# A graph-attention layer whose edge softmax moves into the loop that sums the edges

## The chip, the core and the metric

One Trainium2 chip, one of its cores. The time is device microseconds of one launch. The kernel before took 3630.11 us in the median of 3 runs (3616.59 to 3639.66).

## What is computed

6250 nodes with 512 features, 100000 edges sorted by destination, padded to 49 node tiles of 128 and 784 edge tiles of 128 (`NT`, `ET`).

```python
xn = layernorm(x)
el = ((xn @ W_src + b_src) * attn_l).sum_per_head()        # 8 heads, one number each
er = ((xn @ W_dst + b_dst) * attn_r).sum_per_head()
v  = xn @ W_val + b_val                                    # 512 wide
e  = leaky_relu(el[src] + er[dst], 0.2)
p  = exp(e - segment_max(e, dst)[dst])
rst = segment_sum(v[src] * p, dst) / segment_sum(p, dst)
x  = x + rst + linear_attention_mix(xn)                    # q, k features, kv product, output matrix
x  = x + mixture_of_experts(layernorm(x))                  # 8 experts, top 2
```

The destinations are skewed: the first node tiles have many edges, the last few.

## The kernel before

The five engines run programs of their own, ordered by semaphores; each queue is served in order. Loops are written with `turns` (some rounds unrolled, the rest a loop over registers). In order of time:

- **Tables and weights.** VectorE folds the attention vectors into `wlr` and computes tables for 832 *steps* (`ST` = 784 + 48). A step is one edge tile seen by one node tile; an edge tile that straddles two node tiles is stepped twice. `k_tab` gives the edge tile of a step, `d_tab` its node tile, `turn_tab` is not zero where a node tile ends.
- **Score pass** (`scores`): for each node tile load x, normalize, transpose, multiply by `wlr`; `el` goes to `el_table` in DRAM.
- **Projections** (`proj`): load x again, split into high and low parts, and multiply by the value and by the query and key weights, 24 products a tile; `v_table` to DRAM, query features kept in SBUF. Meanwhile GpSimd gathers `el[src]` for all 784 edge tiles with one indirect DMA each (L587), no wait between the 16 of a group.
- **Mix**, 49 tiles, its chain on VectorE.
- **Expansion of er** (`expand`, `er_of`, `keep_er`): 104 groups of 8 steps. One-hot rows in bf16 (L1080), transposed on TensorE (L1474), product with the three bf16 parts of er (L1340), a running sum that joins straddled tiles (L1066, L1075), stored by ScalarE (L743).
- **Segment maximum and exponential** over all edges at once (L1092 to L1170): forward and backward scans over 6272 columns.
- **Edge loop** (L601 on GpSimd, L1175 on VectorE, L1521 on TensorE, L778 on ScalarE). For each step GpSimd gathers 128 rows of 512 values (L608), having waited for VectorE to free that slot of 16; VectorE makes one-hot rows for 4 steps at a time (L1178), copies the tile's `p` behind the values (L1184) and multiplies them by it (L1186); TensorE adds one-hot times (values, p), twice 260 columns, into two PSUM banks (L1527). It reads `turn_tab` four steps at a time (L1523). At a turn it closes the sum with zero matmuls, waits until ScalarE has copied it out and opens the next; ScalarE does nothing in other steps. The expert weights load under this loop on SP's queue.
- **Join** (divide by the denominators, add, normalize, route), **experts** (105 tiles), **combination** (two gathered rows for each token, three pairs of buffers).

Runtime values come into an engine's registers through `looked_up` (L408), one load instruction of several registers from a table in SBUF:

Of the kernel before, what the change touches and what calls it, by code (L numbers as in the profile page):

```python
# [7 lines left out]
F32 = mybir.dt.float32  # L14
F32R = mybir.dt.float32r
I32 = mybir.dt.int32
U16 = mybir.dt.uint16
U32 = mybir.dt.uint32
# [14 lines left out]
CH = 16  # L33
CJ = -(-E // (P * CH))
ET = CH * CJ
EP = ET * P
CL = CJ * P
ST = ET + NT - 1
BIG = 1.0e30
# [3 lines left out]
U = 16  # L43
G = 8
HALF = (D + H) // 2
V = 4
SG = ST // G
# [8 lines left out]
assert NT % RG == 0 and XT <= P and XT - (TOP * NP) // P <= SPARE and ROWS < 2 ** 16 and XT % 4 == 1  # L56
assert NT % 4 == 1 and ST % U == 0 and SG % 2 == 0 and U % (2 * V) == 0 and NT % 2 == 1

SEMAPHORES = (
    "dst_scan_in", "dst_stepped", "el_idx", "el_in0", "el_in1", "el_kept", "el_stored",  # L60
    "ends_stepped", "ends_tp", "er_carried", "er_got", "er_hot", "er_hot_t", "er_kept", "er_mm",
    "er_split", "er_summed", "er_tp", "experts_in", "fin_st0", "fin_st1", "fold_mm", "fold_out",
    "fold_v", "g_in", "g_mm", "g_out", "ident_ready", "jn_m", "den_all", "jn_x",
    "lg_mm", "lg_tp", "lg_xt", "rt_link", "rt_sub", "rt_exp", "rt_mask", "rt_rank",
    "rt_pos", "tok_put", "tab_cols", "tab_rows", "tabs_ready", "e_tp", "e_xhi", "e_xt", "e_hmm",
    "e_gelu", "e_htp", "e_hhi", "e_ht", "e_ymm", "e_out", "c_half", "y_slots", "c_out", "mx_mm",
    "mx_n1", "mx_n2", "mx_norm", "mx_out", "mx_qn", "mx_b", "mx_st0", "mx_st1", "mx_st2", "mx_st3",
    "mx_x0", "mx_x1", "mx_x2", "mx_x3", "p_ready", "p_row", "p_set", "pen_ready", "pj_kexp",
    "pj_kf", "pj_kmin", "pj_kv", "pj_tt", "pj_q", "pj_qf", "pj_st0", "pj_st1", "pj_tp", "pj_v",
    "pj_vout", "pj_x0", "pj_x1", "pj_xhi", "pj_xn", "pj_xt", "pw_hi", "pw_lo", "r_zeroed",  # L70
    "row_back", "row_in", "row_v", "sc_mm", "sc_out", "sc_tp", "sc_xn", "sc_xt", "scan_done",
    "scan_ends", "scan_v", "setup_in", "sm", "sm_diff", "st_agg", "st_eps", "st_inv", "st_seen",
    "st_x0", "st_x1", "st_x2", "st_x3", "step_idx", "step_mm", "step_pv", "tab_begun", "tab_d",
    "tab_k", "tab_mm", "tile_out", "tile_sum", "tp_el", "tp_el_out", "tp_m", "tp_m_out", "v_set",
    "w_hi", "w_lo", "weights_in", "wo_in", "pj_x2", "pj_x3")

GATHERED = 16 * (ST // U)

# [7 lines left out]
def chained(first, count, *users):  # L86

    done, table = count, {}
    for name, n in users:
# [7 lines left out]
        **chained(f"rows_gathered{j}", GATHERED, (f"eg_in{j}", quarter(j, XT))),  # L97
        **chained(f"st_x{j}", quarter(j), (f"jn_a{j}", quarter(j)), (f"cx_in{j}", quarter(j))),
        **chained(f"mx_x{j}", quarter(j), (f"jn_b{j}", quarter(j)), (f"out_st{j}", quarter(j))),
        **chained(f"mx_st{j}", quarter(j), (f"xm_st{j}", quarter(j)), (f"ei_in{j}", quarter(j, XT, 8))),  # L100
        **chained(f"pj_x{j}", quarter(j), (f"xn_st{j}", quarter(j)), (f"ei_in{4 + j}", quarter(4 + j, XT, 8))),
    }.items()},
    **chained("rows_gathered4", GATHERED, ("cy_in0", 0)),
    **chained("rows_gathered5", GATHERED, ("cy_in1", 0)),
    **chained("rows_gathered6", GATHERED, ("cy_in2", 0)),
    **chained("setup_in", 16 * SETUP_DMAS, ("ey_st0", 0)),
    **chained("weights_in", 16 * WEIGHT_DMAS, ("ey_st1", 0)),
    **chained("dst_scan_in", 16 * CH, ("ey_st2", 0)),
    **chained("wo_in", 16, ("ey_st3", 0)),
    **chained("p_row", 2, ("tok_zero", 1)),  # L110
    **chained("el_stored", 16, ("tok_cleared", 16)),
    **chained("st_agg", NT, ("jn_ag", NT)),
    **chained("st_eps", NT, ("jn_eps", NT)),
# [1550 lines left out]
```

## Time and profile before

| | us |
|---|---|
| median of 3 runs | 3630.11 |
| the profiled execution | 3639.22 |
| its span | 3637.3 |
| busy: TensorE matmul, weight load | 2455.7 (68%), 1812.1 (50%) |
| busy: VectorE, ScalarE, GpSimd | 1936.7 (53%), 801.6 (22%), 2218.3 (61%) |
| mean granted TensorE clock | 0.825 |

The profile records what each engine executed and what ended the idle time before it. PE is TensorE, PEld its weight loads, DVE VectorE, ACT ScalarE, POOL GpSimd, SP the queue that only issues DMAs. A q behind the name is that engine's queue: register, branch and DMA-issuing instructions, which count as busy nowhere. A matmul of fp32 runs as two passes, so it shows twice.

### The profile page before, as it was taken

What the parts mean: (1) busy time and instruction counts of PE and PEld (TensorE: products, weight loads), DVE (VectorE), ACT (ScalarE), POOL (GpSimd) and SP (SyncE); (2) the same over time, 40 slices, a digit from 0 to 9 for tenths busy, and PEclk for the clock granted to TensorE, in tenths of its full rate; (3) what the DMA queues carried; (4) which work ended last, traced back from release to release, by engine and by line L of the source; (5) the groups of instructions that cost most, each with busy time, mean ns of one, the idle gap of its engine ahead of it and who ended that gap; (6) DMA issues with size and microseconds to landing.
All of it is one profiled execution on the core that took longest, in us unless ns stands there. A gap on an engine that the chain in (4) does not pass through costs nothing.

```text
span 3637.3 us, 51220 instructions
## 1 busy us (share of the span) xinstructions
PE 2455.7 (68%) x11466; PEld 1812.1 (50%) x11467; DVE 1936.7 (53%) x3885; ACT 801.6 (22%) x2972; POOL 2218.3 (61%) x2337
## 2 busy tenths in 40 slices
PE   5988888666555532777777787777774332999910
PEld 5966666433344421444454555555454332888810
DVE  6533333289555557655566666656655432444444
ACT  1233333210455531000000000000006331333300
POOL 2377777777677741777777777777764444222245
PEclk9999999799555555999989899999995555999965
DMA  4322222145300001756666666666667894444479
GB/s 153 93 54 54 53 55 55 50 128 147 40 3 3 3 2 65 230 170 170 174 175 177 182 181 187 180 185 191 187 180 203 157 143 81 136 145 145 146 256 330
DMA packets 244492, 479.08 MB, mean 132 GB/s; under 512 B 78448, under 2 KB 82672, under 8 KB 244320
## 3 DMA queue, kind: packets, MB, share of 16 engines
q0 software_dynamic: 111024, 274.70, 28.3%
q1 hardware_dynamic: 123824, 186.09, 18.8%
q10 hardware_dynamic: 9600, 17.78, 1.3%
q8 instruction: 17, 0.28, 0.0%
q14 instruction: 27, 0.22, 0.0%
HBM read 373.15 MB, written 105.25 MB: 132 GB/s over the span
## 4 chain that ended last, share of the span: by engine, by line
POOL 38%; issue 22%; PE 15%; DMA 15%; DVE 7%; ACT 1%; POOLq 1%; SPq 0%; DVEq 0%; ACTq 0%
POOL got_el L587 21%; POOL arena L608 14%; PE bank L1340 11%; DMA arena<-v_table,idx 6%; PE bank L1345 3%; DMA arena<-agg 2%; DMA xn_table<-arena 2%; DMA arena<-y_table,slot_of 1%; DVE arena L1186 1%; POOL idx L604 1%; ACT arena L810 1%; DMA arena<-x_mid 1%; DMA out<-arena 1%; POOL token_of L622 1%; POOL arena L656 1%
## 5 line engine op out<-in xcount | busy, mean ns | idle before, releaser
L1527 PE MATMUL bank<-arena 128*128 128x260 f32 x3328 | 961.5, 428 | 278.8 <-DVE arena L1186 269.4
L608 POOL DMA_INDIRECT arena<-v_table,idx x832 | 914.8, 1100 | 320.1 <-issue 207.3
L587 POOL DMA_INDIRECT got_el<-el_table,idx_el x784 | 809.9, 1033 | 290.4 <-issue 254.7
L1527 PEld LDWEIGHTS bank<-arena 128*128 128x128 f32 x3328 | 632.7, 205 | 598.8 <-DVE arena L1186 503.0
L1186 DVE TENSOR_TENSOR arena<-arena 128x512 f32<-128x512 f32 x832 | 575.1, 692 | 441.1 <-DMA arena<-v_table,idx 439.8
L1345 PE MATMUL bank<-ident,arena 128*128 128x128 f32 x1324 | 268.2, 326 | 316.6 <-DVE arena L1213 170.6
L1340 PE MATMUL bank<-arena 128*128 128x16 f32 (+5 forms) x1476 | 410.0, 418 | 70.5 <-DVE arena L1037 61.3
L1340 PEld LDWEIGHTS bank<-arena 128*128 128x128 f32 x1476 | 299.0, 277 | 155.1 <-issue 106.4
L1345 PEld LDWEIGHTS bank<-ident,arena 128*128 128x128 f32 x1324 | 194.3, 174 | 357.5 <-DVE arena L1213 175.1
L783 ACT ACTIVATE arena<-bank 128x260 f32<-128x260 f32 x98 | 32.6, 385 | 1239.9 <-PE bank L1516 1239.9
L645 POOL DMA_INDIRECT arena<-xn_table,e_idx x105 | 99.2, 945 | 287.3 <-PE bank L1345 266.2
L1340 PE MATMUL bank<-er_parts,arena 128*128 x832 | 120.7, 199 | 138.0 <-issue 137.9
L1292 DVE TENSOR_TENSOR xt_lo<-bank,xt_hi 128x512 fp32r<-128x512 f32 x105 | 72.6, 691 | 219.0 <-ACT xt_hi L834 219.0
L1340 PEld LDWEIGHTS bank<-er_parts,arena 128*128 128x128 bf16 x832 | 87.0, 105 | 188.9 <-issue 165.0
L1184 DVE COPY arena<-arena 128x8 f32 x832 | 142.3, 171 | 67.3 <-PE bank L1527 38.7
L1178 DVE TENSOR_TENSOR arena<-col_no,dst_local 128x512 f32<-128x512 f32 x208 | 142.4, 685 | 5.5 <-ACT arena L775 5.5
L656 POOL DMA_INDIRECT arena<-y_table,slot_of x98 | 98.2, 1002 | 76.7 <-DVE arena L1331 30.1
L708 ACT ACTIVATE ends_step<-ends_of (+1 forms) x832 | 106.3, 205 | 158.4 <-issue 158.4
L1080 DVE TENSOR_TENSOR arena<-col_no,dst_local 128x1024 bf16<-128x1024 f32 x104 | 126.2, 1214 | 15.6 <-PE bank L1474 15.6
L1340 PE MATMUL bank<-w_hi,xt_hi 128*128 x420 | 129.4, 308 | 2.7 <-DVE xt_lo L1292 2.7
L810 ACT ACTIVATE arena<-arena,den_all 128x64 f32<-128x64 f32 x392 | 98.6, 334 | 137.2 <-DMA arena<-agg 137.2
L743 ACT ACTIVATE arena<-arena 128x8 f32 x832 | 106.8, 210 | 98.6 <-issue 97.0
(263 smaller groups left out, 3671.3 us busy)
## 6 DMA issues: line engine op xcount, KB each, us to landing
arena<-in_x SPq DMA_DIRECT2D x147, 256.0 KB, 2.7
y_table<-arena SPq DMA_DIRECT2D x105, 256.0 KB, 2.5
arena<-v_table,idx POOLq DMA_INDIRECT x832, 3.8
agg<-arena ACTq DMA_DIRECT2D x49, 260.0 KB, 3.6
got_el<-el_table,idx_el POOLq DMA_INDIRECT x784
v_table<-arena SPq DMA_DIRECT2D x49, 256.0 KB, 2.0
x_mix<-arena SPq DMA_DIRECT2D x49, 256.0 KB, 2.9
arena<-agg SPq DMA_DIRECT2D x49, 256.0 KB, 5.3
```

The costliest lines, as they stand in the source:

```text
L587: pool.indirect_dma_start(got_el[:, slot, c, :], None, el_table, bass.IndirectOffsetOnAxis(ap=idx_el[:, slot, c:c + 1], axis=0))\
L608: pool.indirect_dma_start(vg[:, j, :], None, v_table, bass.IndirectOffsetOnAxis(ap=idx[:, j:j + 1], axis=0))\
L656: pool.indirect_dma_start(cy[:, j * TOP + k, :], None, y_table, bass.IndirectOffsetOnAxis(ap=slot_of[:, t, k:k + 1], axis=0)).then_inc(s(f ...
L743: last = act.activation(e_er_flat[:, bass.ds(k * H, H)], er_run[:, slot, :, 1 + i], ACT.Copy)
L810: last = act.activation(da[:, j, cols], da[:, j, cols], ACT.Copy, scale=den_all[:, t * H + h:t * H + h + 1])
L1080: dve.tensor_tensor(hot_b[:, slot], col_no[:].unsqueeze(1).broadcast_to([P, G, P]), dst_local[:, bass.ds(g * G, G)].unsqueeze(2).broadcast ...
L1178: dve.tensor_tensor(hot[:, j // V % 2], col_no[:].unsqueeze(1).broadcast_to([P, V, P]), dst_local[:, bass.ds(t, V)].unsqueeze(2).broadcast ...
L1184: dve.tensor_copy(pv[:, b, D:D + H], e_el_flat[:, bass.ds(k * H, H)])
L1186: dve.tensor_tensor(pv[:, b, 0:D].rearrange("p (h f) -> p h f", h=H), vg[:, j, :].rearrange("p (h f) -> p h f", h=H), e_el_flat[:, bass.ds ...
L1340: last = pe.matmul(dst, a, b, start=(opened and i == 0), stop=(closed and i == n - 1))
L1345: last = pe.transpose(dst[:, c * P:(c + 1) * P], src[:, c * P:(c + 1) * P], ident[:])
L1527: last = pe.matmul(bank[i][:, 0:HALF], hot[:, j // V % 2, j % V, :], pv[:, j % V, i * HALF:(i + 1) * HALF], start=False, stop=False)
```

## The change

- **Scores travel with the values.** The score pass is gone. In the projections TensorE computes the scores of each tile as well (nine products), VectorE writes `el` as 8 more columns behind the values (`v_table` is 520 wide) and takes the statistics there. Query features go to DRAM and come back in the mix. The gathers of `el` are gone.
- **Tables in step order.** Sources and destinations are picked into step order by fp32 matmuls with one-hot rows; each engine gets tables of its own (`pe_tab`, `act_tab`, `chunk_tab`, `tile_tab`).
- **Softmax chunk by chunk.** The expansion of er and the maximum over all edges are gone. The edge loop runs in 52 chunks of 16 steps. Between the steps of a chunk the engines prepare the next one: one-hot rows, er by 16 matmuls, leaky relu, segment maximum in the chunk joined to a carried one, exponential. The sum that is open at a chunk's end is scaled by exp(old maximum - new maximum).
- **Accumulators.** One 512-column bank for the sum (two in turn) and one bank for all denominators. ScalarE copies a bank after every step, a dummy one where no tile has ended; SP stores a finished tile.
- **GpSimd** copies indices once per chunk and waits for free slots once per four gathers, with 32 slots.
- **Behind the loop.** The expert weights load after it; the combination has two pairs of buffers.

```diff
@@ GpSimd: values @@
+            def values(c, j, r):
+                wait_past(pool, s("e_lin"), c, 3)
+                look_up(c + 1, (j + 1) % 4)
+                apart(pool, s("step_idx"), c + 1)
+                for i in range(U):
+                    if later(c, 2) and i % 4 == 0:
+                        apart(pool, s("step_pv"), c * U + (i + 4 - 2 * U))
+                    pool.indirect_dma_start(vg[:, j % 2 * U + i, :], None, v_table,
+                                            bass.IndirectOffsetOnAxis(ap=idx[:, j, i:i + 1], axis=0))\
+                        .then_inc(s(f"rows_in{j % 2}"), 16)
@@ ScalarE: finish -> snapshots @@
+            def snapshots(t, n):
+                places = looked_up(ENGINE.Activation, act_tab, t * 2, 2 * n, 4 * D)
+                counts = looked_up(ENGINE.Activation, act_tab, t * 2 + 2 * ST, 2 * n, 32768)
+                for i in range(n):
+                    (src_, dst_), (closed, stored) = places[2 * i:2 * i + 2], counts[2 * i:2 * i + 2]
+                    act.wait_ge(s("step_mm"), t + (i + 1))
+                    if later(t, 1) or i:
+                        act.wait_ge(s("act_step"), t + i)
+                    act.wait_ge(s("tile_sum"), closed)
+                    act.wait_ge(s("fin_st"), stored)
+                    act.activation(fin[:, bass.ds(dst_, D)], ps[:, bass.ds(src_, D)], ACT.Copy).then_inc(s("act_step"), 1)
...
+                snapshots(c * U, 4)
+                snapshots(c * U + 4, 4)
+                snapshots(c * U + 8, 1)
+                if more:
+                    factor(c + 1)
+                snapshots(c * U + 9, 4)
+                if more:
+                    weights(c + 1, 1 - b)
+                snapshots(c * U + 13, 3)
@@ VectorE @@
+            def rescaled(c):
+                dve.wait_ge(s("rb_mm"), c)
+                dve.tensor_scalar(r_all[:], prep[:, 3 * P:3 * P + H], 1.0, None, ALU.add).then_inc(s("r_sum"), 1)
+                apart(dve, s("r_sum"), c)
+                d, = looked_up(ENGINE.DVE, chunk_tab, c, 1, NT - 1)
+                odd, = looked_up(ENGINE.DVE, chunk_tab, c + NCH, 1, 1)
+                dve.tensor_tensor(acc_kept.rearrange("p (h f) -> p h f", h=H),
+                                  ps[:, bass.ds(odd * D, D)].rearrange("p (h f) -> p h f", h=H),
+                                  r_all[:].unsqueeze(2).broadcast_to([P, H, HF]), ALU.mult)
+                dve.tensor_tensor(den_kept[:], ps[:, bass.ds(d * H + DEN * D, H)], r_all[:], ALU.mult).then_inc(s("rescaled"), 1)
...
+            def chunk(c, b, r):
...
+                dve.wait_ge(s("p_exp"), c + 1)
+                for i in range(U):
+                    step(c * U + i, i, b)
+                    if i == 1 and later(c, 1):
+                        rescaled(c)
...
+                    if i == 2:
+                        turned_hot(c + 1, n, q)
+                    elif i == 4:
+                        scored(c + 1, n, q)
+                    elif i == 7:
+                        run_max(c + 1, n)
+                    elif i == 9:
+                        linked(c + 1)
+                    elif i == 12:
+                        joined_max(c + 1, n)
+                    elif i == 15:
+                        shifted(c + 1, n)
@@ TensorE @@
+            def expanded(c):
+                pe.wait_ge(s("hot_t"), c + 1)
+                for g in range(2):
+                    tiles = looked_up(ENGINE.PE, d_tab, c * U + g * 8, 8, NT - 1)
+                    for i, d in enumerate(tiles):
+                        i += g * 8
+                        last = product(prep[:, i * 3 * H:(i + 1) * 3 * H],
+                                       [(hot_t[:, i * P:(i + 1) * P], er_flat[:, bass.ds(d * 3 * H, 3 * H)])])
...
+            def factors(c):
+                pe.wait_ge(s("e_sub"), c + 1)
+                pe.wait_ge(s("fac_in"), c + 1)
+                product(prep[:, 3 * P:3 * P + H], [(hot_first[:], diag[:])]).then_inc(s("rb_mm"), 1)
...
+            def step(t, i, b):
+                acc, other = looked_up(ENGINE.PE, pe_tab, t + 3 * ST, 2, D)
+                den, turn, freed = looked_up(ENGINE.PE, pe_tab, t * 3, 3, DEN * D + NT * H)
+                pe.wait_ge(s("step_pv"), t + 1)
+                lhs = hot[:, i // V % 2, i % V, :]
+                pe.matmul(ps[:, bass.ds(den, H)], lhs, p_buf[:, b, i * H:(i + 1) * H], start=False, stop=False)
+                pe.matmul(ps[:, bass.ds(acc, D)], lhs, pv[:, i % V, :], start=False, stop=False).then_inc(s("step_mm"), 1)
+                with pe.If(turn):
+                    nothing(ps[:, bass.ds(den, H)], H, False, True)
+                    nothing(ps[:, bass.ds(den + H, H)], H, True, False)
+                    nothing(ps[:, bass.ds(acc, D)], D, False, True).then_inc(s("tile_sum"), 1)
+                    pe.wait_ge(s("act_step"), freed)
+                    nothing(ps[:, bass.ds(other, D)], D, True, False)
+
+            def chunk(c, b, r):
...
+                    pe.wait_ge(s("rescaled"), c)
+                    pe.matmul(ps[:, bass.ds(acc, D)], ident[:], acc_kept, start=True, stop=False)
+                    pe.matmul(ps[:, bass.ds(den, H)], ident[:], den_kept[:], start=True, stop=False)
...
+                if more:
+                    acc, = looked_up(ENGINE.PE, pe_tab, (c + 1) * U + 3 * ST, 1, D)
+                    den, = looked_up(ENGINE.PE, pe_tab, (c + 1) * (3 * U), 1, DEN * D + NT * H)
+                    nothing(ps[:, bass.ds(acc, D)], D, False, True)
+                    nothing(ps[:, bass.ds(den, H)], H, False, True)
+                    factors(c + 1)
```

## Rows read from the trace of the kernel before

**Rows 1.** Busy time by stage: start:end, length, each engine (instructions), clock, DMA share, GB/s.
```profile
0.00:50.00 50.00, 17.02 (x68) 14.91 (x69) 26.93 (x41) 3.36 (x6) 4.23 (x21) 1.00 0.59 198
50.00:182.00 132.00, 122.00 (x588) 121.04 (x588) 81.48 (x247) 33.00 (x51) 50.74 (x98) 1.00 0.35 95
182.00:719.00 537.00, 433.75 (x1904) 317.89 (x1904) 161.99 (x259) 183.54 (x981) 394.88 (x449) 0.96 0.22 54
719.00:919.00 200.00, 124.36 (x400) 65.12 (x400) 176.20 (x213) 19.92 (x51) 148.95 (x161) 0.96 0.48 129
919.00:1438.00 519.00, 245.64 (x1772) 184.32 (x1772) 301.18 (x457) 237.47 (x964) 298.69 (x276) 0.51 0.09 7
1438.00:2722.00 1284.00, 993.39 (x3514) 642.31 (x3515) 776.19 (x1870) 41.92 (x144) 961.29 (x935) 0.93 0.65 186
3082.00:3474.00 392.00, 384.46 (x2520) 338.32 (x2520) 179.60 (x315) 143.22 (x316) 99.11 (x105) 0.98 0.45 140
```

**Rows 2.** Waits in the edge loop (1440 to 2720 us): total, times, longest.
```profile
DVE arena L1186 <- DMA arena<-v_table,idx: 438.2, 641, 6.6
```

**Rows 3.** Groups of instructions by shape: busy us, mean ns | idle before, releasers.
```profile
L608 POOL DMA_INDIRECT arena<-v_table,idx x832 | 914.8, 1100 | 320.1 <-issue 207.3 <-POOL idx L604 81.0 <-DVE arena L1186 31.8
L587 POOL DMA_INDIRECT got_el<-el_table,idx_el x784 | 809.9, 1033 | 290.4 <-issue 254.7 <-POOL idx_el L583 35.7
L1186 DVE TENSOR_TENSOR arena<-arena 128x512 f32<-128x512 f32 x832 | 575.1, 692 | 441.1 <-DMA arena<-v_table,idx 439.8
L1340 PE MATMUL bank<-arena 128*128 128x16 f32 x392 | 84.6, 357 | 0.0
L912 DVE TENSOR_TENSOR arena<-arena 1x832 f32<-1x832 f32 x1 | 1.0, 1011 | 0.0
```

**Rows 4.** Register loads of L410 by queue and table: ns least/median/most, first and last start.
```profile
L410 PEldq TENSOR_LOAD <-turn_tab x208: 982/987/1785, 1411.4 to 2717.6; - x104
L410 PEldq TENSOR_LOAD <-x_tab x106: 294/610/813, 3085.6 to 3469.9; - x106
L410 PEldq TENSOR_LOAD <-d_tab x104: 1917/1922/2113, 923.3 to 1303.8; - x104
L410 ACTq TENSOR_LOAD <-keep_tab x104: 1707/1717/1747, 927.8 to 1306.9; - x104
```

**Rows 5.** Timeline of TensorE's weight loads around a turn: start, length, group.
```profile
2007.69 0.11 PEld L1516 LDWEIGHTS bank<-zeros 1*128 1x128 bf16 x2 [1.04 <-ACT arena L783]
2008.93 1.37 PEld L1527 LDWEIGHTS bank<-arena 128*128 128x128 f32 x4 [1.13 <-DVE arena L1186]
```

**Rows 6.** Timeline of TensorE in the expansion of er: start, length, group.
```profile
1102.43 1.17 PE L1340 MATMUL bank<-er_parts,arena 128*128 x8 [1.31 <-issue]
```

**Rows 7.** Timeline of TensorE in the edge loop.
```profile
2064.41 10.96 PE L1527 MATMUL bank<-arena 128*128 128x260 f32 x36 [1.76 <-DVE arena L1186]
...
2079.97 1.15 PE L1527 MATMUL bank<-arena 128*128 128x260 f32 x4 [0.37 <-DVE arena L1186]
...
2086.48 1.72 PE L1527 MATMUL bank<-arena 128*128 128x260 f32 x4 [1.28 <-DVE arena L1186]
```

**Rows 8.** The branch of each step on TensorE's queue (L1530), ns.
```profile
L1530 PEldq COMPARE_BRANCH  x832: 75/207/351, 1445.9 to 2723.0; - x167
```

**Rows 9.** Groups of instructions by shape: the reduction, the scan, a copy of 512 columns.
```profile
L1066 DVE TENSOR_REDUCE arena<-bank 128x64 f32<-128x192 f32 x104 | 37.2, 357 | 149.0 <-PE bank L1340 149.0
L1075 DVE TENSOR_TENSOR_SCAN arena<-arena 128x72 f32<-128x72 f32 x104 | 31.9, 307 | 23.1 <-ACT arena L743 15.6 <-DVE arena L1070 0.3
L674 ACT ACTIVATE arena<-bank 128x512 f32<-128x512 f32 x49 | 29.3, 598 | 95.1 <-PE bank L1345 95.1
```

**Rows 10.** DMA issues: KB each, median us from issue to landing.
```profile
arena<-in_w SPq DMA_DIRECT2D x2, 2048.0 KB, 27.1
```

**Rows 11.** Waits in the combination (3480 to 3637 us).
```profile
DVE arena L1328 <- DMA arena<-y_table,slot_of: 51.4, 27, 5.2
POOL arena L656 <- DVE arena L1331: 30.1, 31, 2.7
```

More of the change, by code:

```diff
@@ L378, in s @@
             return sems[name]
-        gathered = [s(f"rows_gathered{j}") for j in range(U)]
         for name in SEMAPHORES:
@@ new lines, in _ @@
+            d_r, turn, odd, aux = (row_[0:1, :] for row_ in row)
+            ones_row = ones[0:1, 0:1].broadcast_to([1, ST])
+            step_of(dve.tensor_scalar(d_r, d128[0:1, :], 1.0 / P, None, ALU.mult))
+            dve.tensor_copy(d_tab[0:1, :], d_r)
+            dve.tensor_copy(chunk_tab[0:1, 0:NCH], d_r[:, 0:ST:U])
+            dve.tensor_scalar(pe3[:, :, 0], d_r, float(H), float(DEN * D), ALU.mult, ALU.add)
+            dve.memset(turn[:, ST - 1:ST], 1.0)
+            step_of(dve.tensor_tensor(turn[:, 0:ST - 1], d_r[:, 1:], d_r[:, 0:ST - 1], ALU.subtract))
@@ L1193, in weights_lo @@
+            dve.wait_ge(s("mx_out"), NT)
+            dve.memset(bank[DUMMY], 0.0).then_inc(s("dummy_set"), 1)
+            turned_hot(0, 0, 0)
+            scored(0, 0, 0)
+            run_max(0, 0)
+            linked(0)
+            joined_max(0, 0)
+            shifted(0, 0)
+            chunks(dve, chunk)
             def weights_lo(c):
@@ L1519, in _ @@
-            ends = []
-            def step(t, j, r):
-                if j % V == 0:
-                    ends[:] = looked_up(ENGINE.PE, turn_tab, t, V, NT)
-                turn = ends[j % V]
-                pe.wait_ge(s("step_pv"), t + 1)
-                for i in range(2):
-                    last = pe.matmul(bank[i][:, 0:HALF], hot[:, j // V % 2, j % V, :], pv[:, j % V, i * HALF:(i + 1) * HALF],
-                                     start=False, stop=False)
-                last.then_inc(s("step_mm"), 1)
-                with pe.If(turn):
-                    empty(False, True).then_inc(s("tile_sum"), 1)
-                    pe.wait_ge(s("tile_out"), turn)
-                    empty(True, False)
@@ new lines, in _ @@
+            pe.wait_ge(s("mx_out"), NT)
+            pe.wait_ge(s("dummy_set"), 1)
+            pe.wait_ge(s("er_split"), 5)
+            expanded(0)
+            turned_e(0)
+            gathered_ends(0)
+            spread_ends(0)
+            turned_max(0)
+            nothing(bank[DEN][:, 0:H], H, True, False)
+            nothing(bank[0], D, True, False).then_inc(s("tile_sum"), 1)
+            chunks(pe, chunk)
+            nothing(bank[DEN][:, (NT - 1) * H:NT * H], H, False, True).then_inc(s("den_sum"), 1)
```

1155 lines of the change are left out of this document (554 added, 601 removed).

## The prediction

> **What bounds the kernel now.** I read the busy time by stage first, then the waits of the longest stage, then the instructions of the queues, which no busy share counts. [rows 1] cut the span: tables 0 to 50 us, score pass to 182, projections to 719, mix to 919, expansion of er and the segment maximum to 1438, the loop over 832 edge steps to 2722; routing, experts and the combination fill the rest. The loop is 1284 us, 1.54 us a step. In it VectorE waits 438 us for gathered rows [rows 2], and GpSimd's gather group [rows 3] fills the stage: 914.8 busy, 207.3 of issue, 81.0 behind its index copy, 31.8 waiting for VectorE. GpSimd sets the pace; VectorE (776 of 1284 us) and TensorE (993) have room. The stretch 919 to 1438 bounds nothing but itself: 519 us at a granted clock of 0.51.
>
> **What the change removes.** The whole stretch 919 to 1438 goes: 519 us [rows 1]. The separate score pass (132 us) goes too, but its table work grows. Some 25 new operations on 832-long rows cost 1.0 us for two tensors [rows 3], about 0.6 for one (estimate), so 20 us; 39 fp32 products that pick edges into step order, at about twice the 84.6/392 = 0.22 us that a pass over 16 columns took [rows 3], 17 us; the copies out of PSUM, checks for equality and splitting of weights I put at 25 us. So projections start near 112 instead of 182: **-70** (bounds -30 and -95). The scores move into the projections: nine products a tile, eight with one pass at 0.22 us and a bias one of two, 2.1 us by 49 tiles: **+103**. TensorE is 434 of 537 us busy there, so I hide nothing of it (bounds +20, if they filled its gaps, and +130). The mix keeps its VectorE chain (176 of 200 us); the q rows that now come from DRAM on SP's queue ride under it, as the score gathers' DMA is gone. Preparing chunk 0 serially costs 10 us more than the stage handover now. The edge loop then starts at 1438-70+103-519+10 = **962 us**.
>
> **The gathers.** Rows are 2080 bytes instead of 2048 (1.6%, hidden). GpSimd without a wait per gather is measured already: (809.9+254.7)/784 = 1.36 us in the score gathers, which have none, against (914.8+207.3)/832 = 1.35 in the value gathers, which have one each [rows 3]. So asking once per four gathers is worth nothing by itself; one index copy per 16 instead of per 8 brings GpSimd to 1.40 us a step.
>
> **The loop on TensorE's queue.** This is where I put the price. Register loads run in the queue, in order, and are in no busy share. They took 0.987 us for four registers of `turn_tab`, 1.922 us for eight of `d_tab`, 0.294 at least for one of `x_tab` [rows 4]: (1.922-0.987)/4 = 0.234 us a register plus 0.05 a load. Today a step pays a quarter of one load of four, 0.25 us. The new `step` makes two loads itself, of two registers (0.52) and of three (0.75): 1.27 us. Around each load come the address computation before it and the wait and dispatch behind it. After a tile's turn the zero matmuls were issued at 2007.69 and the next weights started at 2008.93, with one four-register load between [rows 5]: 1.24-0.99 = 0.25 us; I take 0.25 for the first load and 0.16 for the second, which has no turn or wait beside it. The two matmuls now have register addresses: eight such took 1.17 us, 0.146 each [rows 6], so 0.29. The branch is 0.207 [rows 8] plus 0.06 to the next instruction (estimate from the same overhead). Step: 1.27+0.41+0.29+0.27 = **2.24 us**, I use 2.2. TensorE's array needs 1.15 us for a step's four passes at full clock and 1.72 at half [rows 7], and the new shapes (8 and 512 columns instead of twice 260) have the same sum of columns; it lies under the queue's 2.2 at either clock. The half clock of [rows 1] in the er stage therefore costs little here.
>
> Per chunk of 16 steps TensorE's queue also has: `expanded`, two loads of eight and 16 matmuls, 2x(1.92+0.16)+2x1.17 = 6.5 us (the price of today's stage); five small products with a wait each, 0.7; at the end two one-register loads (0.45 each with overhead), two zero matmuls, `factors`, 1.3; the restoring matmuls' dispatch 0.3. And one wait cannot overlap: the old sum may be scaled only after the last step, so VectorE does a small add (0.17, an estimate, as a quarter of the 692 ns multiply), two register loads (0.3 each by TensorE's price, plus overhead: 0.9), the 512-wide multiply (0.69 [rows 3]) and a small one (0.17), with the 0.45 us product before and 0.3 of handovers: 2.7 us while TensorE's queue stands. Chunk: 16x2.2+6.5+0.7+1.3+0.3+2.7 = **46.7 us**. 52 of them, less one preparation, plus 48 turns at 0.6 us (four zero matmuls with register addresses) give 2417+29: about **2440 us, +1156**.
>
> **The other engines beneath it.** VectorE per chunk: 16x0.69+4x0.69 = 13.8; hot rows over 2048 elements between 0.7 and 2.8 (one and four times the 512-wide multiply, as no row has the form; I take 1.7); the sum of three er parts 0.56 (PSUM, twice today's 357 ns less overhead); four scans of 128, each below twice 307 ns, 1.8 [rows 9]; about fifteen small operations 3.2; the rescale 1.0: 22 to 24 us, 26 with links. ScalarE now copies 512 columns every step, 0.598 us each [rows 9], each behind its predecessor (0.2), and loads 64 registers a chunk: eight took 1.717 us [rows 4], 0.21 each and 0.05 a load, 13.8+12.8+2.9 for exponentials, DMA issues and load overhead = 29.5 us. Both are under 46.7, as is GpSimd's 22.4. TensorE waits for ScalarE only at a turn, for a copy one tile old.
>
> **After the loop.** The expert weights (two DMAs of 2 MB took 27.1 us to land [rows 10], four of 1 MB beside them) used to load under the loop and now wait for its end, and the join's first loads queue behind them on SP: +30. The combination has two pairs of buffers instead of three; there VectorE already waits 51.4 us for gathers and GpSimd 30.1 for buffers [rows 11]: +1 us a tile, +50. Sum: 962+2440+(3637-2722)+80 = 4397 us of span. The profiled run took 3639.2, 0.25% above the median; I forecast **4390 us**.
>
> **Which steps decide.** Break-even is a loop of 3637-962-995 = 1680 us, 32.3 us a chunk. The register loads alone, with nothing between them, are 16x1.27+3.8+1.2 = 25.3 us a chunk on TensorE, 1316 us, more than the loop of today. A step must fall below 1.3 us, the length of its two loads, before the change is worth anything.
>
> The Trainium skill (DMA: Bandwidth & Descriptors, section "Latency and other measured facts") gives a register load a floor of about 600 ns. By that the two-register and the one-register loads would each be dearer, 832x0.08+52x6x0.3 = 160 us in all. The trace disagrees: loads of one register took 0.294 us [rows 4]. The sum stays as it is.
>
> **Rivals.** (a) *Hidden loads, ScalarE's bound, the other side.* If the queue ran its loads under the array for free, the next bound is ScalarE's 29.5 us a chunk: 1534 us, total 3490. For it: in the expert stage one load for each of 105 tiles hides (array 384 of 392 us busy [rows 1]). Against: there it is one load in 3.7 us of array work, here two in 1.15. It decides below 32.3 us a chunk. 0.09. (b) *The design's promise*, GpSimd's 1.40 us a step: 1165, total 3120. It needs ScalarE's copies to cost nothing too. 0.03. (c) *Halfway*, 31 to 33 us a chunk, 3600 to 3670. 0.03. (d) *No overlap at all* of loads and array, as each step's matmuls wait for the multiply: 2.2+1.15 us a step, +950, total about 5340. Against it, nine steps after a turn took 10.96 us [rows 7], 1.22 each, with their loads nearly hidden. 0.05. (e) *Fetching the code.* The Trainium skill (Runtime: NRT & Kernel Launch, "Instruction fetch mechanics") says that a taken branch to outside the two pages held forces a fetch. No loop of today's trace shows it.
> The forecast has 0.70.
>
> **How the numbers follow.** The step between 1.95 and 2.4 us is -210 to +170; the chunk's exposed wait between 1.8 and 4 us, -45 to +70; projections and setup -60 to +90. Together 4100 to 4650, which takes in (e). What is left out is (a) to (d), 0.20. A change of 1% is what three runs of this kernel can tell. Faster 0.12, within 1% 0.03, slower 0.85.
>
> **What would show it.** Right: a loop near 47 us per 16 steps; TensorE's loads at 0.5 and 0.75 us filling more than half of its queue; GpSimd waiting for `step_pv` for most of the loop; VectorE waiting for `step_mm`; ScalarE behind TensorE, not before it. Wrong: VectorE still waiting for gathers; a loop of under 33 us a chunk; the scores hidden in the projections; clock changes that move the chunk's length.

## The result, and where the time went

The kernel after takes **4257.11 us** (median of 10 runs, 4240.06 to 4264.14), the kernel before 3637.33 in the same comparison (10 runs): 1.1705 times, 95% interval 1.1681 to 1.1728. The forecast was 4390, the range 4100 to 4650. The profiled execution after has a span of 4255.8 us, 141 less than the 4397 of the forecast's sum.

Busy time by stage, kernel after, in the columns of [rows 1]: tables, projections, mix, preparation of chunk 0, edge loop, the rest.

```profile
0.00:103.00 103.00, 35.35 (x173) 30.44 (x174) 63.31 (x120) 7.93 (x10) 5.85 (x27) 0.82 0.28 97
103.00:611.00 508.00, 493.37 (x2409) 377.08 (x2410) 221.46 (x515) 81.62 (x152) 41.48 (x101) 0.97 0.23 70
611.00:812.00 201.00, 124.66 (x381) 56.83 (x379) 161.26 (x191) 18.06 (x47) 27.31 (x30) 0.95 0.58 191
812.00:832.00 20.00, 4.92 (x24) 2.75 (x24) 7.08 (x22) 0.51 (x2) 0.00 (x0) 0.53 0.21 67
832.00:3263.00 2431.00, 1864.85 (x5047) 853.31 (x5047) 989.31 (x2160) 510.86 (x933) 814.85 (x849) 0.70 0.38 105
3263.00:4255.00 992.00, 516.83 (x3214) 464.34 (x3214) 411.84 (x800) 282.65 (x774) 364.34 (x400) 0.69 0.62 168
```

The stages before the loop took 1438 us and take 832 now: -606. The loop grew from 1284 to 2431: +1147. What follows grew from 915 to 993: +78. The saving is real and larger than forecast; the loop gives nearly twice as much back.

In the loop no compute engine is near its limit in the mean of the stretch: VectorE 41%, ScalarE 21%, GpSimd 34%, TensorE's array 77% at a granted clock of 0.70. The waits of that stretch (total, times, longest) name TensorE's queue:

```profile
POOL arena L609 <- DVE arena L1171: 1524.9, 199, 188.8
ACT arena L748 <- PE ps L1531: 1409.8, 569, 9.5
PEld ps L1530 <- issue: 920.7, 814, 2.5
```

GpSimd waits for freed slots, where [rows 2] had VectorE waiting for GpSimd. ScalarE waits for TensorE. TensorE's weight loads (L1530 is a step's first matmul) wait 920.7 us for "issue", that is for nothing which the view knows: for their own queue. What fills it are the register loads and the branch, which answer to [rows 4, 8] (least/median/most ns). A step's load of two registers is the median of the first row; with a second load of three in each step (experiment 2) the median of the same queue is 750. The third row has loads of one register on VectorE's queue:

```profile
L414 PEldq TENSOR_LOAD <-arena x1972: 282/528/2646, 816.3 to 3262.0; - x198
L414 ACTq TENSOR_LOAD <-arena x520: 466/1710/2634, 831.2 to 3260.0; - x174
L414 DVEq TENSOR_LOAD <-arena x102: 282/285/921, 869.3 to 3231.0; - x102
```
```profile
L1532 PEldq COMPARE_BRANCH  x832: 68/207/336, 832.2 to 3263.1; - x167
```

The timeline of the weight loads (start, length, group, idle before) shows the step:

```profile
1987.93 0.69 PEld L1530 LDWEIGHTS ps<-arena 128*128 128x128 f32 x2 [1.02 <-issue]
...
1990.19 0.56 PEld L1530 LDWEIGHTS ps<-arena 128*128 128x128 f32 x2 [1.15 <-issue]
...
1992.43 0.30 PEld L1530 LDWEIGHTS ps<-arena 128*128 128x128 f32 x2 [1.07 <-issue]
...
1994.69 0.30 PEld L1530 LDWEIGHTS ps<-arena 128*128 128x128 f32 x2 [1.74 <-issue]
```

From step to step 2.26, 2.24 and 2.26 us. The first pair of loads runs at half clock (0.69 for two), the last two at full (0.30), and the distance is the same: the array's clock does not enter. It stays out by a narrow margin. Where the array works through steps at half clock without idle time, their 512-column passes start 2.13 us apart:

```profile
1437.12 2.05 PE L1531 MATMUL ps<-arena 128*128 128x512 f32 x2
...
1439.25 2.06 PE L1531 MATMUL ps<-arena 128*128 128x512 f32 x2
```

At full clock they can start 1.08 us apart (1466.45 and 1467.53 us in experiment 6). So at half clock, by a granted mean of 0.70 some 60% of the loop (an estimate), the array is nearly full, only some 0.1 us a step under the queue. At the end of the chunk of the loads shown above stands the rescaling:

```profile
2000.08 0.55 PEld L1356 LDWEIGHTS ps<-diag,hot_first 8*128 8x128 f32 x2 [0.28 <-issue]
2003.52 0.50 PEld L1545 LDWEIGHTS ps<-arena,ident 128*128 128x128 f32 x2 [2.89 <-issue]
```

From the factors' product to the restoring matmul pass 3.4 us. In them the queue also makes the two one-register loads ahead of the wait; the rest of the time it stands.

### The profile page after: what moved, and what is told of

Its sections match the earlier page's. It is cut to its first block, busy times and chain, and to the rows that moved or that the text cites. A ratio compares the mean times of both kernels' runs of the same rounds, so it can differ in the third digit from the quotient of the medians.

```text
span 4255.8 us, 53123 instructions
## 1 busy us (share of the span) xinstructions
PE 3040.0 (71%) x11245; PEld 1784.7 (42%) x11246; DVE 1854.3 (44%) x3806; ACT 901.6 (21%) x1917; POOL 1253.8 (29%) x1406
## 4 chain that ended last, share of the span: by engine, by line
PE 63%; issue 13%; DMA 11%; DVE 8%; SPq 2%; DVEq 1%; ACT 1%; POOL 1%; ACTq 0%; POOLq 0%
PE ps L1531 27%; PE ps L1356 22%; PE ps L1530 6%; DMA x_mix<-arena 3%; DMA arena<-y_table,slot_of 3%; PE ps L1361 3%; DMA arena<-agg 2%; PE ps L1545 2%; DVE arena L1171 2%; DMA xn_table<-arena 2%; PE ps L1523 1%; DVEq L414 1%; POOL arena L660 1%; ACT arena L790 1%; POOL token_of L626 1%
## 5 line engine op out<-in xcount | busy, mean ns | idle before, releaser
L1531 PE MATMUL ps<-arena 128*128 128x512 f32 x1664 | 1334.4, 896 | 0.0
L748 ACT ACTIVATE arena<-ps x832 | 496.9, 597 | 1923.4 <-PE ps L1531 1409.8
L1530 PEld LDWEIGHTS ps<-arena 128*128 128x128 f32 x1664 | 362.5, 260 | 926.0 <-issue 920.7
L1356 PE MATMUL ps<-arena 128*128 (+4 forms) x1994 | 469.5, 336 | 229.2 <-issue 145.1
L1530 PE MATMUL ps<-arena 128*128 128x8 f32 x1664 | 376.6, 299 | 320.4 <-issue 232.6
L1356 PEld LDWEIGHTS ps<-arena 128*128 128x128 f32 (+1 forms) x1994 | 299.1, 192 | 424.3 <-issue 293.8
L1361 PE MATMUL ps<-ident,arena 128*128 128x128 f32 x1128 | 213.4, 307 | 271.4 <-DVE arena L1228 194.1
L1531 PEld LDWEIGHTS ps<-arena 128*128 128x128 f32 x1664 | 361.5, 268 | 0.0
L1361 PEld LDWEIGHTS ps<-ident,arena 128*128 128x128 f32 x1128 | 151.1, 160 | 291.7 <-DVE arena L1228 198.7
L1116 DVE TENSOR_REDUCE arena<-ps 128x128 f32<-128x384 f32 x52 | 29.0, 558 | 438.6 <-PE ps L1356 438.6
L1545 PE MATMUL ps<-arena,ident 128*128 128x512 f32 x102 | 96.5, 1046 | 109.7 <-DVE den_kept L1163 109.7
L1168 DVE TENSOR_TENSOR arena<-col_no,arena 128x512 f32<-128x512 f32 x208 | 142.6, 686 | 35.4 <-ACT arena L736 35.4
L1356 PE MATMUL ps<-w_hi,xt_hi 128*128 x420 | 128.7, 306 | 2.6 <-DVE xt_lo L1308 2.6
```

The lines of the kernel that those rows point to most:

```text
L748: act.activation(fin[:, bass.ds(dst_, D)], ps[:, bass.ds(src_, D)], ACT.Copy).then_inc(s("act_step"), 1)
L1168: dve.tensor_tensor(hot[:, i // V % 2], col_no[:].unsqueeze(1).broadcast_to([P, V, P]), dst_local[:, bass.ds(t, V)].unsqueeze(2).broadcast ...
L1356: last = pe.matmul(dst, a, b, start=(opened and i == 0), stop=(closed and i == n - 1))
L1361: last = pe.transpose(dst[:, c * P:(c + 1) * P], src[:, c * P:(c + 1) * P], ident[:])
L1530: pe.matmul(ps[:, bass.ds(den, H)], lhs, p_buf[:, b, i * H:(i + 1) * H], start=False, stop=False)
L1531: pe.matmul(ps[:, bass.ds(acc, D)], lhs, pv[:, i % V, :], start=False, stop=False).then_inc(s("step_mm"), 1)
```

## The experiments

Each is the kernel after with one edit, unless said otherwise; line numbers shift by a few. They ran in four sets, each with the kernel before beside it, whose median there was 3618.66 to 3626.33 us and 3637.33 in the comparison above. A difference of less than about 20 us against the 4257.11 of the kernel after is therefore not told apart from the set. Experiments 3 and 4 and both of experiment 10 ran in one set and can be compared with each other.

**1. Two registers fewer in a step.**

```
-    acc, other = looked_up(ENGINE.PE, pe_tab, t + 3 * ST, 2, D)
-    den, turn, freed = looked_up(ENGINE.PE, pe_tab, t * 3, 3, ...)
+    acc, = looked_up(ENGINE.PE, pe_tab, t + 3 * ST, 1, D)
+    den, turn = looked_up(ENGINE.PE, pe_tab, t * 3, 2, ...)
...
     with pe.If(turn):
+        other, = looked_up(ENGINE.PE, pe_tab, t + 3 * ST + 1, 1, D)
+        freed, = looked_up(ENGINE.PE, pe_tab, t * 3 + 2, 1, ST)
```

> TensorE's step loads two registers fewer: `other` and `freed` are loaded only inside the 48 turns. Queue theory (the loads run in TensorE's queue, in order, and set the step): one register less in each of two loads, 2 x 0.234 = 0.47 us a step, 832 steps: -390 us, given back 48 x 0.7 = 35 us inside the turns; loop 2431 -> about 2075, total about 3900. Rival (the loads hide under the array, and the 46.7 us of a chunk come from somewhere else: the copies of ScalarE, the rescaling): no change, 4257.

Measured 3901.77 us, ratio to before 1.0777 [1.0731, 1.0824]; the loop's stretch is 2081 us (2075 expected).

**2. One load more in a step.** Its values are used in the branch and inside the turn.

```
+    den2, turn2, freed2 = looked_up(ENGINE.PE, pe_tab, t * 3, 3, ...)
...
-    with pe.If(turn):
+    with pe.If(turn2):
```

> TensorE's step makes a third load, of three registers again (0.75 us, plus 0.12 of address work ahead of it). Queue theory: +0.87 us a step, 832 steps: +724 us, total about 4980. Rival (loads hidden): within 1% of 4257.

Measured 4992.72 us, 1.3791 [1.3733, 1.3849]. With experiment 1 it gives one price: -355 us for two registers less (with 35 given back in the turns, 0.234 us a register), +736 for a load of three more. Busy time by stage says something else too:

```profile
832.00:3995.00 3163.00, 2457.22 (x5032) 1006.07 (x5030) 1009.60 (x2159) 508.40 (x929) 832.01 (x849) 0.50 0.29 81
```

The granted clock is 0.50, the array at half speed all through, and still the price is that of the loads: 732 us of loop (3163 against 2431) over 832 steps is 0.88 us a step, against 0.87 expected.

**3. More loads on ScalarE.** A second load of the counts for every four steps.

> ScalarE loads its table of counts twice, 32 registers more a chunk: 7 us more in its own queue, 29.5 -> about 37 us a chunk by the prediction's sum. Theory (TensorE's queue sets 47 us a chunk): within 20 us of 4257. Rival (ScalarE sets the pace, or TensorE waits for it): up to +360 us.

Measured 4251.38 us, 1.1739 [1.1692, 1.1786]: no change. ScalarE's 29.5 us a chunk lay beneath, rival (a)'s engine is not the bound.

**4. VectorE's loads before its wait.**

```
     def rescaled(c):
+        d, = looked_up(ENGINE.DVE, chunk_tab, c, 1, NT - 1)
+        odd, = looked_up(ENGINE.DVE, chunk_tab, c + NCH, 1, 1)
         dve.wait_ge(s("rb_mm"), c)
...
-        d, = looked_up(ENGINE.DVE, chunk_tab, c, 1, NT - 1)
-        odd, = looked_up(ENGINE.DVE, chunk_tab, c + NCH, 1, 1)
```

> Only VectorE's two register loads of a chunk's rescaling are made before it waits for the factors, instead of after. If the rescaling is an exposed wait of TensorE's queue (prediction: 2.7 us, of which the two loads 0.9 at my price), a chunk falls by 0.6 to 0.9 us and the total by 30 to 46 us, to about 4215. If TensorE's queue is late there for another reason, nothing changes: 4257.

Measured 4207.79 us, 1.1628 [1.1589, 1.1667]: -49 us against 4257.11 and -44 against experiment 3, which ran beside it and changed nothing. The wait of the restoring matmul, kernel after and this one:

```profile
  DVE den_kept L1163: 109.7, 51
```
```profile
  DVE den_kept L1163: 66.7, 51
```

43 us less over 51 chunks, 0.84 each. The rescaling is an exposed wait, as priced.

**5. TensorE loads for four steps at once.** One load of five tile numbers; bank, denominator address and turn are computed from them in the queue.

```
+    if i % V == 0 and (i or not later(t, 1)):
+        tiles_of[:] = looked_up(ENGINE.PE, pe_tab, t + 3 * ST, V + 1, NT - 1)
+    d, after_ = tiles_of[i % V:i % V + 2]
...
-    pe.matmul(ps[:, bass.ds(den, H)], lhs, p_buf[...], ...)
-    pe.matmul(ps[:, bass.ds(acc, D)], lhs, pv[:, i % V, :], ...)
+    pe.matmul(ps[:, bass.ds(d * H + DEN * D, H)], lhs, p_buf[...], ...)
+    pe.matmul(ps[:, bass.ds((d % 2) * D, D)], lhs, pv[:, i % V, :], ...)
-    with pe.If(turn):
+    with pe.If(after_ - d):
```

> TensorE loads the node tile's number for four steps at once (five registers, 1.22 us for four steps) and computes bank, denominator address and turn from it; the loads at a chunk's end go. Queue theory: a step's queue falls from 2.24 to about 1.1 us, under the array's 1.15 (full clock) to 1.72 us (half): the chunk becomes 16 x 1.15 to 1.72, plus 6.5 for the expansion, 3 to 4 exposed for the rescaling and 1.5 of small products: 30 to 38 us; ScalarE's 29.5 lies just below. Loop 1560 to 1980, total 3390 to 3800, I take 3600. If ScalarE's copies (one each step, each behind its step) were what sets the chunk of 46.7, this changes nothing: 4257.

Measured **3413.35 us**, 0.9427 [0.9394, 0.9461] of the kernel before. The same algorithm is 844 us faster than the kernel after, by the addresses' way into the queue alone. The total is 187 us under the 3600 expected, inside its range: the loop's stretch took 1609 us at a granted clock of 0.84.

**6. The same, ScalarE copies only at a turn, and experiment 4's edit.**

```
-    places = looked_up(ENGINE.Activation, act_tab, t * 2, 2 * n, 4 * D)
-    counts = looked_up(ENGINE.Activation, act_tab, t * 2 + 2 * ST, 2 * n, 32768)
+    ds = looked_up(ENGINE.Activation, act_tab, t, n + 1, NT)
     for i in range(n):
+        d = ds[i]
+        with act.If(ds[i + 1] - d):
+            closed, stored = looked_up(ENGINE.Activation, act_tab, ..., 2, 32768)
...
+            act.activation(fin[:, bass.ds((d % 4) * D, D)], ps[:, bass.ds((d % 2) * D, D)], ACT.Copy)
```

> As e5, and ScalarE copies only at a turn (49 copies instead of 832, five registers loaded for four steps instead of 16), and VectorE loads its two registers before it waits for the factors. Queue theory: the rescaling's exposed wait falls by 0.9 us a chunk (-46 us); ScalarE no longer stands at 29.5 us a chunk, so what is left is TensorE's queue and array: 28 to 36 us a chunk, total 3300 to 3700, I take 3500; below e5 by 50 to 150. If neither loads nor ScalarE set the chunk: 4257.

Measured 3372.4 us, 0.9302 [0.9266, 0.9339]: 41 us under experiment 5, about what experiment 4's edit gave alone. So taking 783 copies off ScalarE is worth nothing that these runs could tell: it did not bind at 31 us a chunk either. The parts of this edit were not run apart.

**7. The expansion spread over four steps** (edit on top of experiment 6: four groups of four registers and four matmuls behind steps 1 to 4, the compare at step 0).

> As e6, and the 16 expansion matmuls of a chunk, with their 16 register loads, are not done in one block of 6.5 us behind the third step but by four behind steps 1 to 4, the one-hot compare two steps earlier. In e6 a chunk takes 30.3 us, of which the array is about 27 busy. If the array ran dry during the block (queue theory), most of the 3 us come back: 28 us a chunk, -80 to -130 us, total 3240 to 3300. If the clock or the rescaling sets the chunk: within 20 us of e6, 3370.

Measured 3537.5 us, 0.9776 [0.9732, 0.9821]: 165 us *slower* than experiment 6. The expectation failed. The loop's stretch of experiment 6, then of this:

```profile
832.00:2397.00 1565.00, 1398.26 (x5034) 712.47 (x5035) 966.33 (x2161) 54.74 (x150) 831.75 (x849) 0.87 0.57 164
```
```profile
832.00:2553.00 1721.00, 1479.17 (x5030) 734.34 (x5029) 961.98 (x2156) 54.76 (x150) 834.33 (x849) 0.81 0.51 149
```

The same matmuls, and 156 us more: 81 are longer busy time of the array, whose granted clock is 0.81 for 0.87, and 75 are more idle time of it. The idle time has a name. In experiment 7, and not in 6, the transposition of the scores (L1503) waits for VectorE to form them. The row is from 1000 to 2200 us:

```profile
PE ps L1503 <- DVE arena L1117: 55.6, 36, 1.5
```

That is 1.54 us each, 79 for 51 chunks. The edit put the last quarter of the expansion directly ahead of this transposition, where experiment 6 leaves VectorE two steps between them. The timelines of TensorE behind a rescaling show the clock, experiment 6 first:

```profile
1462.37 1.89 PE L1551 MATMUL ps<-arena,ident 128*128 128x512 f32 x2 [1.36 <-DVE den_kept L1161]
...
1464.76 1.71 PE L1538 MATMUL ps<-arena 128*128 128x512 f32 x2
...
1466.45 1.10 PE L1538 MATMUL ps<-arena 128*128 128x512 f32 x2
...
1470.14 1.22 PE L1354 MATMUL ps<-arena 128*128 x8 [1.32 <-issue]
```
```profile
1493.24 1.29 PE L1553 MATMUL ps<-arena,ident 128*128 128x512 f32 x2 [1.62 <-DVE den_kept L1161]
...
1495.03 2.05 PE L1540 MATMUL ps<-arena 128*128 128x512 f32 x2
...
1497.16 2.05 PE L1540 MATMUL ps<-arena 128*128 128x512 f32 x2
...
1501.50 1.10 PE L1540 MATMUL ps<-arena 128*128 128x512 f32 x2
```

In both, the passes run at half clock behind the wait. In this chunk of experiment 6 the two 512-column passes are back at 1.10 us 4 us after the restoring matmul, in this one of experiment 7 8 us after; the array has no idle time in between in either. One chunk each does not say how the others went, and why the clock stayed low for longer is not shown. The block of 6.5 us of queue also costs less in one piece than I had counted: in experiment 6 the next steps' passes on its two sides start at 1467.53 and 1471.65, 4.12 us apart for 1.08 of a step, so it cost the array 3.0 us. There was less to win by spreading it, and the new wait and the lower clock took more than that; what each of the two would cost alone was not run.

**8. Half of the expansion inside the rescaling's wait** (on top of experiment 6).

```
     if more:
+        expanded(c + 1, (0,))
     if later(c, 1):
         tiles_of[:] = looked_up(ENGINE.PE, pe_tab, ...)
         pe.wait_ge(s("rescaled"), c)
```

> As e6, but the first half of a chunk's expansion (one load of eight registers and eight matmuls, 3.3 us of TensorE's queue) runs while TensorE waits for the rescaled sum, with the factors' product in a PSUM bank of its own and the one-hot compare moved to step 13 of the chunk before. If the rescaling stands as a wait of about 3 us in TensorE's queue (queue theory), the half block costs nothing there: 30.3 -> 27.3 us a chunk, -150 us, total about 3220; with the granted clock no lower than e6's 0.87 in the loop. If the array's clock is what e12 lost by, and the four short stretches of e12 caused it, this kernel, with its work in one piece, must not show it. Rival (VectorE is the last to come: the compare of 0.7 us is in its chain): -50 us or less, 3320 or more.

Measured **3325.72 us**, 0.916 [0.9127, 0.9192] of the kernel before and the fastest here: -47, not -150. The granted clock of the loop is 0.86, against 0.87. The waits of TensorE in the loop, experiment 6 and this one:

```profile
PE ps L1551 <- DVE den_kept L1161: 69.0, 51, 1.4
```
```profile
PE ps L1556 <- issue: 73.9, 50, 2.2
PE ps L1355 <- issue: 62.2, 51, 2.6
```

The wait for VectorE is gone from the restoring matmul and its own queue has taken its place. So the number is the one that I gave the rival, but its cause is not: VectorE was not last. I had counted the 3 us of the wait as empty, but experiment 6's load of five registers (1.22 us) and a chunk's end already ran in it; what was left is the 69 us of the row, 1.35 a chunk, of which 47 came back.

**9. GpSimd's waits.** The kernel *before* with one wait per four value gathers:

```
-    if later(t, U):
-        apart(pool, s("step_pv"), t + (1 - U))
+    if later(t, U) and j % 4 == 0:
+        apart(pool, s("step_pv"), t + (4 - U))
```

> The kernel before with one part of the change alone: GpSimd waits for `step_pv` once per four value gathers (for the place of the fourth) instead of before each. There GpSimd sets the pace of the loop, so this is where it could show. Prediction's claim (a step is 1.35 us with a wait each, the score gathers without any wait 1.36): within 10 us of the kernel before, 3619 in the last runs. Rival (each wait costs GpSimd 0.05 us or more, as the design of the change supposes): 40 us faster or more.

Measured 3623.88 us against 3621.12, ratio 1.0002 [0.9985, 1.0019]. GpSimd's gathers there, in the columns of [rows 3]:

```profile
L608 POOL DMA_INDIRECT arena<-v_table,idx x832 | 914.1, 1099 | 319.8 <-issue 217.2 <-POOL idx L604 81.0 <-DVE arena L1186 21.6
```

Against 914.8 busy and 207.3 of issue: the 612 waits that went cost nothing where GpSimd is the bound. The other way round, in the kernel after:

> The kernel after with GpSimd's wait before each gather instead of once per four. GpSimd waits for freed slots there most of the loop, so both theories expect no change: 4257 within 15 us. A change of more would mean that the ring of 32 slots matters.

Measured 4248.4 us, 1.1731 [1.1696, 1.1767]: no change.

**10. The projections.** Their stage was to grow by 103 us and fell by 29. VectorE's last operation of a tile, kernel before and after, gives the tile's length as (last - first)/48:

```profile
L987 DVE TENSOR_TENSOR arena<-bank,arena x49: 679/681/692, 190.2 to 676.4; 128x512 f32<-128x512 f32 x49
```
```profile
L1034 DVE TENSOR_TENSOR arena<-ps,arena x49: 678/680/681, 109.3 to 569.1; 128x512 f32<-128x512 f32 x49
```

10.13 us before, 9.58 after, with more work in it. The waits of TensorE in that stage of the kernel before, ScalarE's loads there, and the timeline at the end of one tile:

```profile
PE bank L1345 <- DVE arena L970: 98.2, 48, 18.9
```
```profile
L410 ACTq TENSOR_LOAD <-k_tab x52: 3360/3377/3922, 190.6 to 695.7; - x52
```
```profile
429.27 2.09 ACT L708 ACTIVATE ends_step<-ends_of  x16 [3.03 <-issue]
...
431.44 0.63 ACT L690 ACTIVATE arena<-arena 128x512 f32<-128x512 f32 x1
...
432.11 0.69 DVE L970 SCALAR_TENSOR_TENSOR arena<-bank,arena 128x512 f32<-128x512 f32 x1 [2.48 <-ACT arena L690]
...
432.93 0.44 PE L1345 MATMUL bank<-ident,arena 128*128 128x128 f32 x2 [1.86 <-DVE arena L970]
```

TensorE waited 2 us a tile for the features (L970), VectorE for ScalarE's exponential (L690), and ahead of that in ScalarE's queue stood `edge_ends`: a load of 16 registers, 3.38 us, in no busy share, and 16 copies. The change deletes it. Experiment: put such a block back into the kernel after.

```
         if not_last(t):
             proj_hi(t + 1, 1 - slot)
+        for i, k in enumerate(looked_up(ENGINE.Activation, d_tab, t * U, U, NT - 1)):
+            last = act.activation(scr[:, i, :], col_no[:, bass.ds(k, 2)], ACT.Copy)
```

> The projections of the kernel after, with the block that ScalarE had in each tile before put back: one load of 16 registers and 16 two-column copies to register addresses (here to a scratch tile that nothing reads). Theory A (that block, about 5.5 us, stood ahead of the exponential in ScalarE's queue and set a tile at 10.96 us before; without it TensorE's array sets 9.66 us): the tile goes back to about 10.9 us, +60 us, total about 4315. Rival B (the tile got shorter for another reason: the score matmuls in the gap, other banks): no change, 4257.

Measured 4289.7 us, 1.1845 [1.1798, 1.1892]: +33 against 4257.11 and +38 against experiment 3, with the tile at 10.49 us:

```profile
L1041 DVE TENSOR_TENSOR arena<-ps,arena x49: 678/680/683, 109.9 to 613.5; 128x512 f32<-128x512 f32 x49
```

The tile is 0.91 us longer, 44 us in all, and the whole loop lies 48 us later. Some 13 of them came back behind the loop. Theory A holds, at 44 us and not 60. The block that was put back is dearer than the old one: its load of 16 registers took 4.06 us in the median, where the row above has 3.38. Even so TensorE waits only 34.0 us for the features in the whole stage, where it had waited 98.2: with the block there, the 61 us of score products fill the gap. Then those products, of which this kernel leaves out the bias and seven of eight:

> Left out: the bias and seven of the eight score products of a tile, so the scores that come out are not those of the layer (the routing of the work doesn't depend on them). The eight 32-column products and the bias take 1.25 us in the trace. If the array sets the projections' pace, a tile falls by 1.1 us and the total by 55 us, to about 4200. If they were hidden in a gap: no change, 4257.

Measured 4185.18 us, 1.1556 [1.1507, 1.1606]: -72 against 4257.11 and -66 against experiment 3, with the tile at 8.48 us:

```profile
L1034 DVE TENSOR_TENSOR arena<-ps,arena x49: 678/680/682, 108.3 to 515.3; 128x512 f32<-128x512 f32 x49
```

1.10 us less a tile, 53 us, as expected: with ScalarE's block gone, the array sets the tile and the scores cost their full length. The profiled run is 79 us shorter: 55 ahead of the loop, 3 in it, 16 in the join and 5 behind it. Experiment 9 has a shorter join too, by 10 us, with the right scores; what shortens it was not followed. The four tiles together: block and no scores 10.13 us (before), scores and no block 9.58 (after), both 10.49, neither 8.48. With the block the scores cost 0.36 us a tile, without it 1.10.

## Why the prediction was right, and what it got wrong

**The loop.** Right in mechanism and size: 2440 forecast, 2431 measured; the step 2.24 forecast and 2.24 to 2.26 measured. The reductions of a chunk's scores (L1116) stand 47.4 us apart from the fourth on (49 of them, 925.8 to 3203.3), against a forecast of 46.7 and 0.6 for a turn. Between the second and the fourth they stand 40.8 and 42.2 us apart (842.8, 883.6, 925.8): the first chunks are shorter, which covers the 9 us. Experiments 1 and 2 show that it is the loads, by the price per register read from [rows 4], and experiment 5 that without them the design wins. The exposed wait, 2.7 us forecast, was 3.4 in the one place shown at half clock, with two register loads of TensorE in it, and the array waited 2.2 on average (109.7/51).

**The rows that the loop's sum rested on.** Three of them were read for more than they held. The half clock's price of four passes, "1.72 at half", took a row of [rows 7] that is 1.72 us long; at half clock a step needs 2.13. The queue's 2.24 is still above it, so the conclusion stands, but with 0.1 us to spare and not 0.5: that is luck. That "loads of one register took 0.294 us" took the least of a row whose median is 610. One register took 285 ns in the median on VectorE's queue, and 295 on TensorE's in experiment 1, where loads of one register are the most frequent; but in the expert stage TensorE's single loads have a median of 627 ns in the kernel after too, and no run says why. And the 0.25 us around a load came from a stretch whose end [rows 5] gives to VectorE. The four overhead terms are confirmed only as a sum: 2.25 less the loads (0.528, 0.750) and the branch (0.207) leaves 0.76 us, and the forecast had 0.41 + 0.29 + 0.06.

**The gathers.** "Worth nothing by itself" holds at both ends (experiment 9).

**After the loop.** +80 forecast, +78 measured. The first join operation came 9 us after the loop and comes 31 after it now, +22 for the forecast's 30; the combination took 157.5 us from its first gather and takes 214, +56 for 50. The sizes fit; the causes given for them, the expert weights' late load and the two pairs of buffers, were not tested by a run:

```profile
L810 ACT ACTIVATE arena<-arena,den_all x392: 331/333/349, 2730.7 to 3033.2; 128x64 f32<-128x64 f32 x196
...
L656 POOL DMA_INDIRECT arena<-y_table,slot_of x98: 940/946/1447, 3479.8 to 3627.5; - x98
```
```profile
L790 ACT ACTIVATE arena<-arena,den_all x392: 331/332/349, 3294.1 to 3595.7; 128x64 f32<-128x64 f32 x196
...
L660 POOL DMA_INDIRECT arena<-y_table,slot_of x98: 942/949/1449, 4041.8 to 4246.2; - x98
```

In the combination the waits of [rows 11] grew from 51.4 and 30.1 us to these:

```profile
DVE arena L1344 <- DMA arena<-y_table,slot_of: 135.0, 33, 5.8
POOL arena L660 <- DVE arena L1347: 78.3, 24, 4.3
```

**Setup and mix.** Projections begin at 103 us, by the prediction's sum 112. The mix is 201 us for 200. Preparing chunk 0 takes the 20 us of its stage, forecast 10. With the loop's -9 and the -2 behind it that makes -9 in all, so the rest of the 141 us is the next term.

**The scores into the projections: the step that failed.** "TensorE is 434 of 537 us busy there, so I hide nothing of it (bounds +20, if they filled its gaps, and +130)". It came to -29 for the forecast's +103, outside its bounds, 132 us under it. The prediction had also named "the scores hidden in the projections" as a sign of being wrong. The stage's time looks like it, though experiment 10 shows that they are not hidden. The miss has two parts. The size: the timeline of TensorE in the kernel after has a 32-column product every 0.11 us, half of the 0.22 of [rows 3] at 16 columns, so a tile's scores take 1.25 us (107.72 to 108.97) and not 2.1, -42 us.

```profile
107.72 0.40 PE L1417 MATMUL ps<-arena,ones 1*128 1x32 f32 x2
...
108.30 0.26 PE L1356 MATMUL ps<-wlr_hl,xp_hi 128*128 128x32 f32 x1
108.41 0.26 PE L1356 MATMUL ps<-wlr_hl,xp_lo 128*128 128x32 f32 x1
...
108.97 0.66 PE L1361 MATMUL ps<-ident,arena 128*128 128x128 f32 x4
```

The cause: the sum left TensorE's 103 idle us of the stage as they were, put the scores beside them, and did not ask who ended them. They ended at ScalarE's `edge_ends`, a part that the change deletes and that my list of removed parts did not have. Without it the idle time goes: about 90 us, from 537 + 61 of scores - 508. Had the block stayed, the scores would have cost about the lower bound: 0.36 us a tile in experiment 10, 18 us.

**The rivals.** (a) and (b) fell: the loads did not hide. But they say what experiment 5 and 6 then did: with the loads out of the way the total is 3413 and 3372, near (a)'s 3490, and what binds there is TensorE, not ScalarE (experiment 6). (d), no overlap, would have been +950; the step is 2.24 to 2.26 and not 3.4. (e) did not come: the sum without stalls for code, 2440, stands above the 2431 measured, which leaves little room for 75 us of them. The jump back to the loop's top comes once in two chunks, and alternate chunks are 47.6 and 47.4 us long. That the rule of the Trainium skill (Runtime: NRT & Kernel Launch, "Instruction fetch mechanics") would cost something in a loop body two chunks long, no run here shows.

"Half clock costs little" held for the kernel after and only for it: its queue was slower than its array. As soon as the queue is fast (experiments 5 to 8) it lies under the array's 2.13 us at half clock, and the clock enters; part of what experiment 7 lost went with it.

## What to carry to other kernels

Price what an engine's queue executes (register loads by the register, branches, address computation) as a bound of its own, beside its busy time: here 2.24 us of queue stood over 1.08 us of array at full clock and 2.13 at half. Values that change at 48 of 832 steps are to be loaded at those 48, or several steps' worth from one number each. When a part of a queue is deleted, look who waited behind it in every stage, also where its busy share was small.

## What the runs showed of the hardware that was not expected

- The granted clock of TensorE in the loop differed between kernels that run the same matmuls there: 0.87 in experiment 6, 0.81 in 7, 0.70 in the kernel after, 0.50 in experiment 2. What decides it is not shown.
- At half clock (1.2 GHz) a step's four passes follow each other every 2.13 us, at full clock (2.4 GHz) every 1.08. A row whose length falls between, like the 1.72 of [rows 7], does not give the price at either clock.
- The price of a register load does not follow the array's clock. 0.234 us a register came from rows at a granted 0.51 (`d_tab`) and 0.93 (`turn_tab`); five registers took 1.22 us in experiment 6 at 0.87, and experiment 2's extra load of three cost 0.88 us a step at 0.50, with its address work.
- A branch on ScalarE is cheap beside TensorE's 207 ns: experiment 6 put 832 of them there, 45 ns in the median, with 257 loads (1.10 us the median), and ScalarE stayed off the path.
